# Delta-rule mixer: router logits issued inside the chunk scan, output projection and residual add one level later

### What does this kernel compute?

```python
q, k, v = (silu(dw_causal_conv(x @ W, conv_w)) for each of the three)
beta = sigmoid(x @ Wb)
T = inverse of (I + strictly lower part of kb @ k.T), per chunk of 32   # kb = k * beta
u, w = T @ (v * beta), T @ kb
def step(S, inp):                                   # the scan over chunks
    u_i = ui - wi @ S
    o_i = qi @ S + tril(qi @ ki.T) @ u_i
    S = S + ki.T @ u_i
local_out, mid_out = dw_causal_conv(v, local_w), dw_causal_conv(v, mid_w)
outs = [local_out, mid_out, delta_out, v]
feats = means, variances and pairwise products of outs, per head
h1 = silu(concat(x, feats) @ r_w1 + r_b1)           # "hidden"
logits = h1 @ r_w2 + r_b2
p = softmax(logits) * (1 - 4 * FLOOR) + FLOOR
mixed = sum(p[i] * outs[i]); two RMS norms with mix_w and onorm_w
x = x + o_n @ Wo                                    # output projection, residual add
```

### Which lines change?

Three things are moved, on TensorE, ScalarE and VectorE alike. The logits are issued after the first scan step's products instead of before `apply_inverse`; ScalarE takes them after the first copy of the state S. The exponentials go from before scan step 1 to step 3, behind the copy of u. The output projection of unit k-2 is issued after the second level's q product instead of before it, and VectorE's residual add after the mask of that level.

```diff
@@ TensorE, half_of
                     level_q(k, 0)
                     project(1, k + 1, (0, 1))
                     level_d(k, 0)
+                    project(1, k + 1, (2, 3))
+                    level_q(k, 1)
                     if started(k - 2):
                         project_out(k - 2)
-                    project(1, k + 1, (2, 3))
-                    level_q(k, 1)
                     project(2, k + 1, (0, 1))
                     level_d(k, 1)
...
                     level_d(k, 3)
-                    if route:
-                        logits(k - 1, k + 1)
                     apply_inverse(k, s)
                     for c in range(8):
...
                         scan_o(k, s, c)
+                        if route and c == 0:
+                            logits(k - 1, k + 1)
                         if c < 7:
                             convolve_mid(k + 1, (c,))
@@ ScalarE, half_of
                         take_hidden(k - 1)
-                        take_logits(k - 1)
                     take_u(k, 0)
                     take_w(k)
                     take_s(k, 0)
                     if route:
-                        exponentials(k - 1)
+                        take_logits(k - 1)
                     for c in range(1, 8):
                         take_u(k, c)
+                        if route and c == 3:
+                            exponentials(k - 1)
                         if c < 7:
                             take_s(k, c)
@@ VectorE, half_of
                     grow_v(k, 0)
-                    if started(k - 2):
-                        add_back(k - 2)
                     if route:
                         products(k - 1, t, 1)
                         made = c.mark(products(k - 1, t, 2))
                     mask_q(k, 1)
+                    if started(k - 2):
+                        add_back(k - 2)
```

### What does the profiler show before the change?

One profiled execution on the slowest core, in us unless ns is written; L12 is line 12 of the kernel. 1 busy time (PEld: TensorE's weight loads), 2 busy tenths in 40 slices (PEclk: granted clock), 3 DMA queues, 4 the chain that ended last, 5 costly groups with the idle time before them and its releaser, 6 DMA issues. The chain is left out here.

```text
span 6257.3 us, 157742 instructions
## 1 busy us (share of the span) xinstructions
PE 5451.6 (87%) x63646; PEld 3821.3 (61%) x63710; DVE 3489.5 (56%) x6633; ACT 1862.2 (30%) x3397; POOL 601.0 (10%) x620
## 2 busy tenths in 40 slices
PE   5888879989999799999999999799777887785998
PEld 2444545448888544568888887677544444444776
DVE  4555566665555666655555555444456666665443
ACT  2333323331111233334444443222222222221222
POOL 3556500000000000000000000000011111110000
PEclk9999889998999799999999999899899999995999
DMA  3000000000000000000000000000000001000000
GB/s 96 0 0 0 0 0 0 0 0 0 0 0 0 0 0 0 0 0 0 0 0 0 0 0 0 0 0 0 16 18 18 18 20 24 19 18 0 0 0 27
DMA packets 38243, 43.48 MB, mean 7 GB/s; under 512 B 6736, under 2 KB 34608, under 8 KB 37552
## 3 DMA queue, kind: packets, MB, share of 16 engines
q1 hardware_dynamic: 32080, 27.90, 1.8%
q10 hardware_dynamic: 5856, 10.77, 0.5%
HBM read 14.96 MB, written 4.19 MB: 3 GB/s over the span
## 5 line engine op out<-in xcount | busy, mean ns | idle before, releaser
L1387 DVE SCALAR_TENSOR_TENSOR large_f<-large_qk_ps,large_e 128x512 f32<-128x512 f32 x257 | 177.8, 692 | 437.5 <-ACT large_e L1347 437.5
L1234 PE MATMUL large_o_ps<-large_v,large_A 128*128 128x65 f32 x3072 | 395.6, 278 | 4.1
L1234 PEld LDWEIGHTS large_o_ps<-large_v,large_A 128*128 128x128 f32 x3072 | 362.1, 191 | 38.3 <-issue 10.8
L490 ACT ACTIVATE latent_probs<-latent_ring 128x1024 f32<-128x1024 f32 x192 | 186.2, 1021 | 299.1 <-PE latent_ring L383 299.1
L1157 DVE TENSOR_TENSOR small_A<-small_scores,consts 128x1024 f32<-128x1024 f32 x128 | 155.0, 1223 | 202.9 <-PE small_scores L1023 202.9
L1023 PE MATMUL small_o_ps<-small_A,small_v_pad 128*128 128x128 f32 x2048 | 263.7, 284 | 0.0
L1023 PEld LDWEIGHTS small_o_ps<-small_A,small_v_pad 128*128 128x128 f32 x2048 | 253.5, 200 | 5.5
L584 DVE TENSOR_REDUCE latent_part<-latent_ring 128x8 f32<-128x1024 f32 x132 | 155.0, 1216 | 177.6 <-PE latent_ring L359 177.6
L1398 DVE TENSOR_TENSOR large_A<-large_scores,large_mask 128x768 f32<-128x768 f32 x256 | 242.9, 949 | 7.3 <-PE large_scores L1234 7.3
L1234 PE MATMUL large_scores<-large_f 64*128 64x256 f32 (+1 forms) x2048 | 238.2, 349 | 0.0
L1234 PEld LDWEIGHTS large_scores<-large_f 64*128 64x128 f32 x2048 | 181.3, 186 | 86.1 <-issue 74.3
(11 more groups left out here) (485 smaller groups left out, 12393.7 us busy)
## 6 DMA issues: line engine op xcount, KB each, us to landing
delta_prod<-delta_v_f SPq DMA_DIRECT2D x272, 70.0 KB
F_w<-F_w_dram ACTq DMA_DIRECT2D x2, 2048.0 KB, 20.0
out_dram<-x SPq DMA_DIRECT2D x1, 4096.0 KB, 15.9
consts<-const_dram ACTq DMA_DIRECT2D x1, 514.5 KB, 3.6
B_w1T<-B_w1T_dram ACTq DMA_DIRECT2D x1, 512.0 KB, 8.4
B_w3T<-B_w3T_dram ACTq DMA_DIRECT2D x1, 512.0 KB, 9.8
B_w2T<-B_w2T_dram ACTq DMA_DIRECT2D x1, 512.0 KB, 11.7
E_wqT<-E_wqT_dram ACTq DMA_DIRECT2D x1, 512.0 KB, 13.5
```

The costliest lines, as they stand in the source:

```text
L490: act.activation(probs[u][:, 8 * p:8 * p + 8, :], pair(T_SLOT[u][p]), ACT.Exp, scale=SCALE).then_inc(expd.sem, 1)
L1234: return pe.matmul(out, lhsT, rhs, start=start, stop=stop, **k)
L1387: vec.scalar_tensor_tensor(f[:, p % 2, :], QK[:], 0.0, e[:, p % 2, :], ALU.max, ALU.add).then_inc(f_ready.sem, 1)
```

### What were the times without the change?

| | |
|---|---|
| median of three runs | 6250.1 us |
| the profiled execution's own time | 6259.31 us, span 6257.3 us |
| TensorE matmul busy | 5451.6 us (87% of the span) |
| TensorE weight loads busy | 3821.3 us (61%) |
| VectorE busy | 3489.5 us (56%) |
| ScalarE busy | 1862.2 us (30%) |
| GpSimd busy | 601.0 us (10%) |
| from the start of one scan to that of the same half one loop turn later | 5321.99 to 5467.22, 145.2 us |

### What was expected?

TensorE, working through one queue in order, was taken to set the pace. Per pair of halves 2 x 2.84 - 3.5 = about +2.2 us, over seven and a half pairs +16 us: 6262 us, range 6228 to 6288.

### What happened to the run time?

Change in run time: +1.2%.

The changed kernel took 6330.62 us (median of four runs, 6321.19 to 6340.16) against 6250.52 us before (median of four, 6248.93 to 6263.91): the medians are 80 us apart, and the measured ratio is 1.0124, 95% interval 1.0109 to 1.0140, which is +78 us. Slower was the likeliest of the three outcomes in the forecast (0.43), but its single time, 6262 us, was only 12 us above the kernel before, and the measured time lies far outside its range of 6228 to 6288 us.

A forecast was written before the change was run, and what follows sets the result against it.

The forecast's parts named there:

- Moving the output projection and the residual add only reorders work: about zero.: One level later, this work was expected only to change order before a boundary that waits for instructions anyway: about zero.
- Without the wait and the logits the scan could start only 1.5 to 2 us sooner, not 5.: Scan start: instructions arriving in pieces of 128 matmuls, 3.75 us each at best, limit the gain to 1.5 and 2.0 us.
- The wait and the logits hid part of this: Before the inverse's application: the 2.16 us wait and 2.84 us of logits covered part of TensorE's regular dry spots.
- The logits cost 2.84 us in the scan, perhaps more.: Scan: six logits matmuls cost 2.84 us where TensorE is busy 6.81 of 8.00 us, at granted clock 0.57, maybe longer.
- A slow clock that ends earlier may give back some of it.: TensorE's slow-clock stretch would start and end earlier, which may return some of the loss; no size given.
- The later exponentials should not delay the next gram.: End of a half: later exponentials reach VectorE's chain with little room, but the next gram should not be delayed.
- The direction: Whole kernel: slower was given chance 0.43, within 0.2% 0.30, faster 0.27.
- The other side, 6220 us with the wait saved at no price,: Dry spots shrink when the stream is rearranged; the 2.16 us wait is saved in 15 halves, 30 us, giving 6220 us.

### Why the prediction had the direction right and the size wrong

**The main cause.** The change made the kernel 1.24% slower (78 us by the ratio, 80 by the medians) by two costs of about equal size. The output projection and the residual add one level later, alone, cost 43 us (0.69%), and 31 of these come from one bank of PSUM: the third convolution projection of the next unit writes the bank that the output projection has just filled, so it must wait until VectorE has added that result back. With the projection written to an idle bank in the same order the kernel was only 12 us (0.19%) above the one before. The logits and exponentials inside the scan, alone, cost 51 us (0.82%). In a half (TensorE's work on one unit of the sequence, 73 us before the change) they took away a wait of 2.0 us for the hidden activations, and in its place came 2.8 us of issue gaps, in which TensorE waited for nothing that the profile shows, 0.8 us of waiting for the inverse, and 1.0 us of slower matmuls. The two parts add to 94 us, 16 more than both together; the intervals of the three ratios leave as much room, so nothing is read into it.

**"Moving the output projection and the residual add only reorders work: about zero." Wrong, and one of two steps that put the time outside the range.** The term measured 43 us, enough by itself to leave the range from 6262 us; the logits' term, below, would have left it as well. The forecast counted on the issue gaps behind the moved work to swallow the difference. It did not read what else uses the bank. Before the change 1.88 us of projection and 1.29 us of level product stood between the output projection and the next writer of its bank, long enough for the addition and the statistics (1.8 us); after it the writer came next and stood still for 2.05 us in every half. The code says it in one line, `elif which == 2: until(pe, out_read, n - 3)`. The stretch from the second level's q product to its d product went from 3.13 us to 7.55 and 7.13 (first and second half of a pair). Of this about 1 us is the output projection itself, which has left the stretch before, 2.05 us are the wait, and about 1.2 us are the four passes behind the wait, which took 3.22 us instead of 1.99 at a granted clock of 0.60. The gaps behind it did not swallow that. The 12 us that stay with the idle bank are mostly a second wait: with VectorE's addition and statistics later, the third level's q product waits 0.8 us a half for its operand.

The Trainium skill, in Perfetto Trace Analysis, section Matmuls, says that independent matmul groups should rotate through different PSUM banks so that reading one out overlaps the next group's matmuls. The trace agrees: 2.05 us of wait with the same bank, none with another.

**"Without the wait and the logits the scan could start only 1.5 to 2 us sooner, not 5." Right in kind, too low in size.** From the last level's d product the scan started 3.4 and 1.5 us sooner in the two halves looked at, and 3.7 and 2.3 us on the mean of each kind (3.1 and 2.6 with the logits moved alone). The 1.5 us of the first half does not follow from the working either: two pieces of 3.75 us from the boundary that it names, 5309.2, end at 5316.70, 0.8 us before the restart at 5317.53. What the step says of TensorE's queue held: it runs dry and starts again at near regular distances. With the logits moved alone, issue gaps rose from 93.0 to 122.1 us in a stretch of 870 us where 24.1 us of waiting for the hidden activations had been. Removing a wait in front of dense small matmuls bought mostly another wait. With the logits between the two products of the inverse, gaps were 98.0 us and the kernel 14 us (0.23%, interval 0.13 to 0.34) faster than before.

**"The wait and the logits hid part of this" (of the regular gaps). Borne out in that stretch, not for the kernel's time.** With two of the three logits matmuls left out in the old place, the stretch from the last level's d product to the last convolution became only 0.8 us shorter, less than half of the four passes' 1.9 us. But the whole kernel was 33 us (0.53%) faster, 2.2 us a half, because untouched stretches of the half became shorter too. So wide matmuls there were not free, and why the rest moved is not shown.

**"The logits cost 2.84 us in the scan, perhaps more." The term was mis-sized, and this is the second failed step.** With the logits and exponentials moved alone, the time from the scan's start to its last convolution grew by 6.8 us in one half of a pair and 3.8 in the other, 5.3 on the mean, while the scan started 2.8 us sooner. The sum had 2.84 against 1.75, about +16 us for the kernel; measured were +51. The rows show two parts of it. One logits pass takes 1061 ns in the median instead of 594 (tile of the router's second weight, one instruction: minimum, median, maximum); by busy time the six cost 4.4 us a half instead of 3.3 (50.31 and 40.04 us in 870 us of the loop). And with the whole change new issue gaps of 1.45 and 1.31 us stand in the scan of the half looked at, which before had one of 0.15. Leaving out two of three logits matmuls in the scan was worth 51 us, 3.4 us a half, against 2.2 in the old place; the intervals of the two overlap. Before:

```profile
L1856 PE MATMUL delta_wide_bank<-delta_h,G_rw x96: 590/594/1222, 4588.0 to 5662.6; 128*128 128x512 f32 x64, 112*128 112x512 f32 x32
```

With the logits moved, alone:

```profile
L1856 PE MATMUL delta_wide_bank<-delta_h,G_rw x96: 590/1061/1222, 4589.8 to 5706.7; 128*128 128x512 f32 x64, 112*128 112x512 f32 x32
```

With the whole change, behind issue gaps of 2.65 and 1.45 us, the granted clock of the scan's first 8 us was 0.54, mostly the lower of TensorE's two levels (1.2 and 2.4 GHz), and the logits now stand just there. The slow stretch existed before, at 0.57, but then it held narrow scan matmuls and two convolution groups, which took 1.94 us each instead of 1.07.

The Trainium skill, in TensorE: Matmul & The Clock Gate, section What's actually happening, says that a gate sets the clock by how busy the engine has recently been. The trace agrees as far as it goes: the slow logits groups of the two halves looked at (5.10 and 4.64 us) stand behind gaps of 2.65 and 1.45 us and of 2.69 and 1.54 us.

**"A slow clock that ends earlier may give back some of it." Wrong.** Over the loop the granted clock fell from 0.92 to 0.89 with the whole change, to 0.89 with the logits moved alone and to 0.91 with the output projection moved alone.

**"The later exponentials should not delay the next gram." Right.** The wait for the convolved outputs at the end of a half was 13.9 us in total before and after, and in the half looked at ScalarE's table load and exponential held one copy of the state back so that TensorE waited 0.22 us.

**The direction** was a close call and partly luck: the single time of 6262 us was 0.19% above the kernel before, and one of the two costs that made it slower was put at nothing.

**The other side, 6220 us with the wait saved at no price,** was not what happened. The kernel that came nearest to it, with the logits inside the inverse, saved 14 us.

**What stays open.** That the issue gaps are a supply of instructions that can't keep up is read from their spacing, and no run changed that supply. The traces bear it out in one more way. The profile's instruction queue moves one packet of 16 KB at a time, and in ten issue gaps looked at, before and after the change, TensorE started again 2.3 to 3.0 us after such a packet (packets at 5314.6, 5318.8, 5386.3, 5392.5 and 5396.4 us before; restarts at 5317.53, 5321.28, 5389.27, 5394.98 and 5398.72). Which engine a packet serves the profile does not say. The reading explains why the removed wait came back and why it came back less with wide matmuls in the dense stretch; it does not explain why leaving out wide matmuls in the old place shortened stretches that were not touched.

### What carries over to other kernels?

Before an operation is moved later, look up who next writes the bank or buffer that it fills: here 3.2 us of other work stood in between, and taking it away cost 31 us. Before a wait is removed, read what its engine does right behind it: in front of a run of tiny matmuls that already stops for "issue" the wait here mostly changed its name. Keep wide matmuls out of a stretch whose rows show a low granted clock: at the head of the scan one of them took 1061 ns in the median against 594, and the busy time of all of them was a third more.

### What did the runs show of the hardware?

Not expected: the spacing of the restarts is not fixed. It was 3.75 us in the rows before the change, and 4.05 (5370.18 to 5374.23), 5.20 (5447.53 to 5452.73) and 3.47 us (5452.73 to 5456.20) after it. The piece between two restarts stayed at about 128 matmuls in the profile's count where it can be read off (17 and 111 from 5452.73 us to the next restart, as before the change 20, 1, 3 and 104 from 5394.98). In the rows looked at, a packet of the instruction queue moved 1.2 to 2.0 us after a restart inside the dense matmuls, about when the 128 were used up, and the next restart came 2.3 to 2.6 us behind it; 1.3 and 2.5 make the 3.75 us of the rows before. For 2.2 us of the gap that ended at 5321.28 us no DMA queue of the core moved anything.

Also not expected: behind the 2.05 us that TensorE waited for the statistics the granted clock was 0.60 for 3.3 us, though it had been 1.00 up to the end of the wait. A wait of that length does not always do it: behind the 2.16 us for the hidden activations before the change it stayed at 1.00, and the six logits passes took 2.84 us.
